# The low half of L1's merged weights is made in slot 11 of a pass instead of slot 7

**Profile.** One profiled execution on the slowest core, in us unless ns is written; L12 is line 12 of the kernel. 1 busy time (PEld: TensorE's weight loads), 2 busy tenths in 40 slices (PEclk: granted clock), 3 DMA queues, 4 the chain that ended last, 5 costly groups with the idle time before them and its releaser, 6 DMA issues.

```text
span 494.1 us, 6573 instructions
## 1 busy us (share of the span) xinstructions
PE 489.1 (99%) x2202; PEld 404.6 (82%) x2202; DVE 360.0 (73%) x584; ACT 176.5 (36%) x272; POOL 2.1 (0%) x8
## 2 busy tenths in 40 slices
PE   8999999999999999999999999999999999999997
PEld 7788887888888888888888888888888888888886
DVE  4887998658675879775868678867676764666664
ACT  5745233235342333333443323332534122333330
POOL 0010000000000000000000000000000000000000
PEclk9999999999999999999999999999999999999999
DMA  8832411611322102332323110252132200130001
GB/s 300 361 110 85 160 70 21 198 64 64 129 68 102 43 0 69 92 117 74 117 86 105 42 42 20 59 168 94 64 102 89 95 13 1 64 122 6 0 1 43
DMA packets 17011, 42.74 MB, mean 87 GB/s; under 512 B 8673, under 2 KB 8929, under 8 KB 16993
## 3 DMA queue, kind: packets, MB, share of 16 engines
q1 hardware_dynamic: 15120, 38.58, 22.9%
q10 hardware_dynamic: 1872, 3.93, 2.3%
HBM read 39.62 MB, written 2.10 MB: 84 GB/s over the span
## 4 chain that ended last, share of the span: by engine, by line
PE 95%; DVE 3%; DMA 1%; issue 0%; SPq 0%; ACT 0%; DVEq 0%
PE act_ps L220 10%; PE act_ps L222 10%; PE act_ps L221 10%; PE lin_ps L222 10%; PE lin_ps L221 10%; PE lin_ps L220 10%; PE out_ps L222 8%; PE out_ps L221 8%; PE out_ps L220 8%; PE aux_ps L222 2%; PE aux_ps L221 2%; PE aux_ps L220 2%; DMA w_raw<-w_dram 1%; PE aux_ps L423 1%; PE aux_ps L425 1%; PE aux_ps L428 1%
## 5 line engine op out<-in xcount | busy, mean ns | idle before, releaser
L499 ACT ACTIVATE act_out<-act_ps 128x512 f32<-128x512 f32 x96 | 57.4, 598 | 246.1 <-PE act_ps L222 238.7
L559 DVE SCALAR_TENSOR_TENSOR hid_f<-act_out,cur_mix,lin_ps 128x512 f32<-128x512 f32 x64 | 47.8, 746 | 68.7 <-PE lin_ps L222 68.7
L572 DVE TENSOR_TENSOR hid_l<-hid_f,hid_h 128x512 fp32r<-128x512 f32 x112 | 77.5, 692 | 3.9
L474 DVE TENSOR_TENSOR ring_l<-raw,ring_h 128x768 fp32r<-128x768 f32 x80 | 76.1, 951 | 0.1
L468 ACT ACTIVATE ring_h<-raw 128x768 fp32r<-128x768 f32 x80 | 66.9, 838 | 0.0
L570 DVE CAST hid_h<-hid_f 128x512 fp32r<-128x512 f32 x112 | 47.9, 427 | 5.0 <-DVE hid_f L556 0.7
L220 PE MATMUL act_ps<-x_h,ring_h 128*128 128x512 f32 x128 | 50.0, 390 | 0.4 <-DVE ring_l L474 0.4
L222 PE MATMUL act_ps<-x_l,ring_h 128*128 128x512 f32 x128 | 49.8, 389 | 0.0
L221 PE MATMUL act_ps<-x_h,ring_l 128*128 128x512 f32 x128 | 49.8, 389 | 0.0
L220 PE MATMUL lin_ps<-x_h,ring_h 128*128 128x512 f32 x128 | 49.8, 389 | 0.0
L221 PE MATMUL lin_ps<-x_h,ring_l 128*128 128x512 f32 x128 | 49.8, 389 | 0.0
(11 more groups left out here) (191 smaller groups left out, 822.0 us busy)
## 6 DMA issues: line engine op xcount, KB each, us to landing
raw<-w_dram SPq DMA_DIRECT2D x44, 768.0 KB, 4.3
w_raw<-w_dram SPq DMA_DIRECT2D x4, 512.0 KB, 6.1
out_dram<-out_sb ACTq DMA_DIRECT2D x7, 256.0 KB, 2.0
x_f<-x_dram ACTq DMA_DIRECT2D x3, 512.0 KB, 4.0
w_t<-w_blocks SPq DMA_DIRECT2D x48, 16.0 KB, 1.8
x_f<-x_dram SPq DMA_DIRECT2D x2, 256.0 KB, 7.5
const_sb<-consts_dram SPq DMA_DIRECT2D x1, 258.0 KB, 5.7
out_sb<-consts_dram ACTq DMA_DIRECT2D x1, 256.0 KB, 2.8
```

The source lines that it names most:

```text
L474: eng.tensor_tensor(l, src, h.bitcast(F32), ALU.subtract).then_inc(weight_split, 1)
L499: nc.scalar.activation(act_out[:, par, :], act_ps[par][:, :], ACT.Gelu_apprx_tanh).then_inc(act_done, 1)
L559: ins = nc.vector.scalar_tensor_tensor(out=hid_f[:, par, :], in0=act_out[:, par, :], scalar=cur_mix[:, e:e + 1], in1=lin_ps[par][:, :], op ...
L572: nc.vector.tensor_tensor(hid_l[:, buf, :], hid_f[:, par, :], hid_h[:, buf, :].bitcast(F32), ALU.subtract).then_inc(hid_split, 1)
```

**Old kernel.**

| what | value |
|---|---|
| median of 3 runs | 496.63 us (496.54 to 497.34) |
| profiled execution | 495.83 us, span 494.1 us |
| TensorE matmul busy | 489.1 us, 99% of the span |
| VectorE busy | 360.0 us, 73% |
| ScalarE busy | 176.5 us, 36% |
| granted TensorE clock, mean | 1.00 |
| chain that ended last | TensorE 95%, VectorE 3%, DMA 1% |

**Task.**

```python
# x (4, 512, 256); cond_8 (4, 8): weights of the experts, per batch row
x = x + L0(x, cond_8)   # w = sum_g cond[g] * weight[g] * mask;   x @ w.T + bias
x = x + L1(x, cond_8)   # x @ W_base.T + b_base + 2 * sum_e cond[e] * (x @ A_e.T) @ B_e.T
x = x + L2(x, cond_8)   # best expert of 8:  (silu(x @ up.T + b) * (x @ gate.T + b)) @ down.T + b
x = x + L3(x, cond_8)   # best 2 of 8, weighed, and a shared one: (gelu(x @ gate) * (x @ up)) @ down
```

**Modification.**

`low_w1` subtracts the high half of L1's weights (`w1_h`, 128x512) from the full ones (`w1_f`) and stores the low half, `w1_l`, which is a view of `xf_l`. `AT_X0` is 5 and `AT_PROD` is 14, so the call moves in VectorE's program from behind the work of slot 7 to behind the work of slot 11. In slot 7 it stood behind two mixing steps; slot 8 has the last mixing step and the turning.

```diff
                         if s in W0_AT:
                             w0_steps(dve, b + 1, W0_AT[s])
                             if s == max(W0_AT):
                                 turn_blocks(dve, b + 1)
-                        if s == AT_X0 + 2:
+                        if s == AT_PROD - 3:
                             low_w1(dve, b + 1)
```

**Forecast.** The prediction took TensorE to bound the kernel, its matmuls following each other every 0.23 us, with one wait for VectorE. Sum: 496.63 - 0.6 = 496.0 us, range 495.6 to 496.8 us.

**Effect.** About level: a run takes 0.15% less time than it did.

| what | before | after |
|---|---|---|
| median of 22 runs each | 496.52 us (495.51 to 497.52) | 495.59 us (494.85 to 496.85) |
| profiled execution, span | 495.83 us, 494.1 us | 496.46 us, 494.7 us |
| TensorE matmul busy | 489.1 us | 489.3 us |
| VectorE busy | 360.0 us | 360.0 us |
| VectorE's share of the chain that ended last | 3% | 0% |

The ratio is 0.9985, with a 95% interval of 0.9979 to 0.9991: 0.5 to 1.0 us less. That is a small gain, but it is clear of the noise.

A forecast was written before the change was run, and what follows sets the result against it.

The forecast's parts named there:

- TensorE waits for VectorE once, in the first pass, and only there can the change win: Whole trace: TensorE's one wait for VectorE is 0.4 us for `ring_l`, in the first pass; the other passes gain nothing.
- The pause costs 0.65 us, and nearly all of it goes: minus 0.6 us: First pass, slot 10's weights: TensorE's pause of about 0.65 us goes nearly whole, minus 0.6 us.
- The weights would be ready 0.25 us before TensorE wants them: First pass: slot 10's weight split ends at about 74.6 instead of 75.2, some 0.25 us before TensorE's need.
- The 0.60 us comes back in slot 11, where 1.27 us were idle, and costs nothing: Slot 11, ahead of the product at 86.69: 0.60 us fits VectorE's 1.27 us idle, leaving 0.67; TensorE's next need untouched.
- The strongest way to slower, VectorE's 0.60 us in slot 11 reaching TensorE in each pass: Slot 11 has less room, three passes each lose 0.60 us: 497.8 us; slower by over 0.2% had chance 0.05.
- L0's turned blocks leave earlier and nothing waits for them: Turned blocks of L0's weights leave VectorE 0.6 us earlier; nothing on TensorE waited for them, so no gain.

**Why the prediction was right.**

The main cause of the gain is that one pause of TensorE in the first pass went from 0.65 to 0.04 us. TensorE, busy for 99% of the span, sets the time of this kernel. In the first of its four passes the low half of slot 10's weights (`ring_l`) came so late from VectorE that TensorE stood still for 0.65 us. The moved subtraction (the low half of L1's weights, `w1_l`, 128x512) held VectorE for 0.60 us ahead of it. From slot 0 of the first pass to slot 0 of the fourth, TensorE took 356.47 us before and 355.86 us after. Moving the subtraction in the first pass only brought the gain (ratio 0.9983, 0.9974 to 0.9993); moving it in the two other passes only brought none (1.0003, 0.9993 to 1.0013).

The chain of waits of the kernel before (start us, us, what) shows how long the backlog was: it leaves TensorE at 61.20 us, goes through VectorE alone from 61.54 us on, with the moved subtraction at 71.87, and returns to TensorE behind the pause at 75.40:

```profile
61.20 0.24 PE lin_ps L222
61.54 0.70 DVE hid_f L556
...
71.87 0.69 DVE xf_l L696
...
74.40 0.88 DVE ring_l L474
75.40 0.49 PE act_ps L220
```

- **TensorE waits for VectorE once, in the first pass, and only there can the change win.** Held. With 2.51 us of further work ahead of the subtraction in slot 7, the other two passes took up 1.04 us of it before they paused. So they had that much room left with the subtraction in slot 7, and taking it out of there could win nothing in them.
- **The pause costs 0.65 us, and nearly all of it goes: minus 0.6 us.** Held: 0.61 us by the trace. The medians moved by 0.93 us, and the interval of the ratio is 0.5 to 1.0 us, so the estimate lies inside it, near its weak end. That 0.6 and 0.61 agree so closely is in part luck: by the forecast's own margin of 0.25 us all of the 0.65 us should have gone, and the 0.04 us that stayed come from the step judged next. The forecast was 496.0 us; 22 runs gave a median of 495.59 us, 0.01 us below the range's lower end of 495.6 us. 496.63 us, from which the sum started, was the median of three runs, and 22 runs gave 496.52 us.
- **The weights would be ready 0.25 us before TensorE wants them.** This step missed, with little harm to the sum. The rows put the split's end at 74.32 + 0.95 = 75.27 us, not at 75.2, and so at 74.67 us once the 0.60 us are gone. TensorE wants the weights not when the matmul starts but when it loads them, 0.22 us ahead. The rows of the weight loads (PEld) before show the pair at its normal distance, 74.42 for the matmul at 74.64, and then the load that had to wait; it would have been due at about 74.65:

```profile
74.42 0.19 PEld L222 LDWEIGHTS out_ps<-hid_l,shared_h 128*128 128x128 f32 x1
75.39 0.19 PEld L220 LDWEIGHTS act_ps<-x_h,ring_h 128*128 128x128 f32 x1 [0.78 <-issue]
```

- After the change the split ended at 74.98 + 0.95 = 75.93 us and the load began at 76.05, 0.12 us behind it, as before the change (75.27 and 75.39), where 75.91 was due. There was no margin: the load was still 0.14 us late, of which 0.04 us reached the matmuls. Before, it was 0.74 us late and 0.65 us reached them. So about 0.1 us of a late load was hidden here, and the rest was paid. The load that waited is that of `ring_h`, the high half, which the matmul at 75.40 reads; the program waits for the low half, `ring_l`, ahead of the unit's first matmul, though only the next matmul reads it. Whether a later wait would have done as well wasn't tried. The load after the change:

```profile
76.05 0.19 PEld L220 LDWEIGHTS act_ps<-x_h,ring_h 128*128 128x128 f32 x1 [0.18 <-issue]
```

- **The 0.60 us comes back in slot 11, where 1.27 us were idle, and costs nothing.** Held: 0.67 us of idle time is left there, as forecast. Slot 11 had room for more: with 2.51 us of further work in it the kernel took 496.46 us, against 496.73 us for the kernel before (and its passes 0.7 us more than with the subtraction alone), while the same work in slot 7 made it 502.95 us.
- **The strongest way to slower, VectorE's 0.60 us in slot 11 reaching TensorE in each pass.** It did not: no new wait is in the trace, and the starts of the matmuls show no new pause. The 2.51 us of added work in slot 11 showed which wait comes first, the one for L0's low half at the head of slot 14, with 0.22, 0.22 and 0.21 us in the three passes.
- **L0's turned blocks leave earlier and nothing waits for them.** Held: counted from the start of slot 0, the turning began at 39.31 us before (75.90 - 36.59) and at 38.71 us after (76.57 - 37.86), and the starts of TensorE's matmuls show no change from it.

That the subtraction as such was not at fault is shown by the kernel that left it in slot 7 and did the first pass's weighing of the experts (1.7 us of small operations) in idle time ahead of slot 0: the same gain, ratio 0.9985 (0.9976 to 0.9994).

The Trainium skill, VectorE: DVE Perf Modes, section "The TRN2 errata", gives (N + 151) / 0.96 ns for a `tensor_tensor` add in fp32. That is 691 ns for N = 512 and, as an estimate from the formula, 1,224 ns for N = 1,024. The traces agree for this subtraction: 0.68 to 0.69 us, and 1.22 to 1.23 us for the wide ones. But that is an instruction's length; what it takes from the instruction behind it is the distance of the starts, 0.60 us here (71.87 to 72.47), and that is what the sum needs.

**What to carry to other kernels.**

Where one engine is 99% busy, look for its pauses one by one, find the helper's stretch without idle time that ends at each, and take work out of that stretch. Which piece it was didn't matter here: the subtraction and the weighing of the experts gave the same. Moving the subtraction in the passes without a pause gained nothing. The Trainium skill, Perfetto Trace Analysis, section "Optimization Strategy", says to go from the gaps on the engine that is being optimized to what released them; this case agrees, as all of its 0.61 us lay in the one gap that named VectorE. To know how much a place can take, add a few microseconds of useless work there: 2.51 us per pass lengthened three passes by 5.6 us in slot 7 and by 0.7 us in slot 11.

**What the runs showed of the hardware.**

- A weight load started 0.22 us ahead of its matmul of 512 columns (74.42 for 74.64) and 0.12 us behind the end of the split that it waited for (75.39 behind 75.27, 76.05 behind 75.93). A load 0.14 us late cost 0.04 us, one 0.74 us late cost 0.65 us. With the added work in slot 7 the loads were due at about 75.90 and 197.64, 0.23 us behind the ones before them, and came 3.25 and 1.57 us late, at a cost of 3.14 and 1.47 us; with it in slot 11 a load due at about 90.82 came 0.33 us late and cost 0.22 us. So about 0.1 us was hidden each time. The first of these late loads:

```profile
79.15 0.19 PEld L221 LDWEIGHTS act_ps<-x_h,ring_h 128*128 128x128 f32 x1 [3.29 <-issue]
```

- The list of waits counts from the end of one matmul to the start of the next. A matmul lasts 0.39 us while the next starts after 0.23 us, so a start that is up to 0.16 us late isn't in the list: at the head of slot 14, with the added work in slot 11, the step was 0.37 us in place of 0.22, and the whole 0.22 us could only be seen from the starts. For the same reason the listed 0.37 us of the main pause was 0.65 us in truth, and 2.88 us was 3.14 us.
- Two executions of nearly the same program differed by 1.27 us before the first pass began, more than the change is worth. A distance between two landmarks inside the trace was the finer measure: two kernels that both had the pause, the one before and the one with the subtraction moved in the later passes only, differed by 0.06 us in it (356.47 and 356.53).
